# Scores of two attention units back to back in every second slot

## The edit

The scores S of units 2j and 2j+1 stand in slot 2j, one directly behind the other; slot 2j+1 has none. The transposes T come three slots behind the slot of their own number and not four. All lists have a new order, the lags of most words change, and other units' copies C are on ScalarE (`PT_ON_ACT`, `REST_ON_ACT`). What is computed, and by which instructions, stays the same.

```diff
-ORDERS = ({"PE": ("S T PV2- | S T Q2 | S T | S T Q3 | S T PV3- | S XT0+ T | S WO0- T WO1- | S T WO2- XT1+ | S T "
-                  "PV0 | S T WO3- | S T | S T XT2+ XT3+ | S T PV1 | S T Q0+ | S T | S T Q1+"),
-           "ACT": ("C E PV2- | C E | C E | C Q2 Q3 E | C PV3- XT0+ E | C E | C XT1+ E | C E | C E | C E | PV0 C E "
-                   "| C XT2+ XT3+ E | C PV1 E | C E | Q0+ C E | C Q1+ E"),
-           "DVE": ("R B0 M K B1 C | R B2 M K C | R B3 A Q1 M K C | R N0 N1 PV2- M K N2 N3 C | R M K C Q2 | R Q3 M "
-                   "K C | R PV3- M K XT0+ C | R M K C | R WO0- WO1- M K C | WO2- R M K C | R XT1+ M K C | R M K C "
-                   "| PV0 R WO3- M K XT2+ C | R M K C | R XT3+ M K C | R PV1 M K Q0+ C"),
-           "POOL": ("U ADD | U ADD | D U ADD | U ADD | U ADD | U ADD | P0 U ADD | P1 U ADD | P2 U ADD | P3 U ADD | "
+ORDERS = ({"PE": ("S0 S1 T | Q2 T | S2 S3 T Q3 | PV3- T | S4 S5 T | WO0- T | S6 S7 WO1- T XT0+ WO2- | XT1+ T XT2+ "
+                  "PV0 | S8 S9 T WO3- | T | S10 S11 T XT3+ PV1 | T | S12 S13 T Q0+ | T | S14 S15 T Q1+ | T PV2"),
+           "ACT": ("C E | PV2- Q2 C E | C E Q3 | PV3- C E | C E | C E | XT0+ XT1+ C E | XT2+ C E | C E | PV0 C E | "
+                   "C E | XT3+ C E | PV1 C E | Q0+ C E | C E Q1+ | C E"),
+           "DVE": ("B0 R M Q1 C K | R M C B1 K | R M C B2 PV2- Q2 K | R M C B3 A K | R M C Q3 N0 PV3- K | R M N1 C "
+                   "N2 K | R M C N3 K WO0- | R M WO1- C XT0+ WO2- XT1+ K | R M XT2+ C K | R M C K | R M C PV0 K "
+                   "WO3- | R M C K | R M C XT3+ K | R M C PV1 K | R M C K | R M C Q0+ K"),
+           "POOL": ("U ADD | U ADD | U ADD | U ADD D | U ADD | U ADD | U ADD | P0 U P1 ADD | P2 P3 U ADD | U ADD | "
                     "U ADD | U ADD | U ADD | U ADD | U ADD | U ADD")},
-          {"PE": ("S T PV2- | S T Q2 | S T | S T Q3 PV3- | S T XT0+ | S T WO0- WO1- WO2- | S T XT1+ WO3- | S T | S "
-                  "XT2+ T PV0 | S T | S T | S T XT3+ | S T PV1 | S T Q0+ | S T | S T Q1+"),
-           "ACT": ("C E PV2- | C E Q2 | C E | C E Q3 PV3- | C E XT0+ | C XT1+ E | C E | C E | C XT2+ E PV0 | C E | "
-                   "C E | C XT3+ E | C E | C PV1 E Q0+ | C E | C Q1+ E"),
-           "DVE": ("C B0 R B1 M B2 | C Q1 R M | C B3 A PV2- N0 R M | N1 C N2 R Q2 M | C N3 R Q3 M | C PV3- R M "
-                   "XT0+ WO0- | WO1- C WO2- R M | C XT1+ R WO3- M | C R M XT2+ | C R M | C R M | C R M | C PV0 R M "
-                   "| XT3+ C R M | C R M | C PV1 Q0+ R M"),
-           "POOL": ("U | U | D U | U | P0 U | P1 U | U | P2 U | U F | U | U | U | U | U | P3 U | U")})
-LAGS = ({"S": 0, "T": 4, "E": 1, "M": 2, "R": 4, "CA": 4, "CD": 5, "U": 4, "K": 1, "ADD": 1},
-        {"S": 0, "T": 4, "E": 0, "M": 0, "R": 2, "CA": 4, "CD": 5, "U": 2})
-
-PT_ON_ACT = ((4, 6, 7, 8, 9, 10, 11, 12, 13, 14, 15), (0, 3, 8, 9, 10, 11, 12, 13, 14))
-REST_ON_ACT = ((1, 2, 3), (0, 1, 2, 3))
+          {"PE": ("S0 S1 T Q2 | T | S2 S3 T Q3 PV3- | T | S4 S5 T WO0- WO1- XT0+ | T WO2- | S6 S7 T WO3- PV0 | T | "
+                  "S8 S9 T XT1+ | T XT2+ | S10 S11 T XT3+ | T PV1 | S12 S13 T Q0+ | T | S14 S15 T Q1+ | PV2 T"),
+           "ACT": ("E C | E C Q2 | E C | E Q3 PV3- C XT0+ | E C | E C | E C | E PV0 C | E C XT1+ | E XT2+ C | E C "
+                   "XT3+ | E C PV1 | E C | E C Q0+ | E C Q1+ | E C PV2"),
+           "DVE": ("B0 Q0 M B1 B2 Q1 B3 A R C | M PV2- R C | M N0 R C | M R C | M Q2 R Q3 C N1 | PV3- M N2 R C N3 "
+                   "| M WO0- WO1- R C XT0+ | M WO2- R C | M WO3- R C | M PV0 R C | M R C | M XT1+ XT2+ R C | M "
+                   "XT3+ R C | M R C | M R PV1 C | M R C"),
+           "POOL": ("U | U D | U | U | U | U | U | P0 U P1 | U P2 P3 | U F | U | U | U | U | U | U")})
+LAGS = ({"S": 0, "T": 3, "E": 1, "M": 2, "R": 3, "CA": 3, "CD": 4, "U": 3, "K": 0, "ADD": 1},
+        {"S": 0, "T": 3, "E": 0, "M": 1, "R": 2, "CA": 3, "CD": 4, "U": 3})
+
+PT_ON_ACT = ((0, 1, 2, 5, 6, 7, 11, 14, 15), (0, 3, 4, 8, 12, 15))
+REST_ON_ACT = ((1, 2), (1, 2))
...
-VALUES_FIRST = {2: [("V", 0)], 4: [("VR", 0), ("V", 1)], 5: [("VR", 1)]}
+VALUES_FIRST = {3: [("V", 0)], 4: [("VR", 0)], 5: [("V", 1), ("VR", 1)]}
...
-            name = word.rstrip("+-").rstrip("0123")
+            name = word.rstrip("+-").rstrip("0123456789")
...
                     if name == "S":
+                        u = i
                         if live(kind, u):
```

## The program it belongs to

```python
q = split_heads((layernorm(x) @ Wq.T + bq) * scale)
k = split_heads(ctx @ Wk.T + bk)
v = split_heads(ctx @ Wv.T + bv)
attn = clip(einsum('bhtd,bhsd->bhts', q, k), -50000, 50000) + mask
attn = softmax(attn, axis=-1)
out = einsum('bhts,bhsd->bhtd', attn, v)
x = x + tanh(g) * (out @ Wo.T + bo)
```

## Where the time went without the edit

| what | before |
|---|---|
| time, median of 3 runs | 1448.59 us (1447.29 to 1451.82) |
| the profiled execution, its own time | 1446.69 us |
| its span | 1444.8 us |
| TensorE matmuls busy | 1299.3 us (90%) |
| VectorE busy | 1027.7 us (71%) |
| ScalarE busy | 858.5 us (59%) |
| GpSimd busy | 734.8 us (51%) |

### Its profile

How to read it: one execution, slowest core, us unless ns; L and a number is a source line. 1 busy time by engine, 2 the same in 40 slices (tenths; PEclk the granted TensorE clock), 3 DMA queues, 4 the chain that set the end, 5 groups by cost and what they waited for, 6 DMA issues and landing times. The chain is left out here.

```text
span 1444.8 us, 23956 instructions
## 1 busy us (share of the span) xinstructions
PE 1299.3 (90%) x7343; PEld 840.9 (58%) x7343; DVE 1027.7 (71%) x2001; ACT 858.5 (59%) x2772; POOL 734.8 (51%) x856
## 2 busy tenths in 40 slices
PE   4779999999999978997999999999997779999998
PEld 2546666666666647775666666666665534444443
DVE  6568788788788736665666767767758557787767
ACT  3266867768668722112668667677683246665874
POOL 2488889888898715642556545555445200004000
PEclk8889999999999979999999999999998889999999
DMA  8001000000000120000000000000012055556892
GB/s 320 1 1 59 1 0 1 1 1 1 2 0 0 37 83 23 2 0 8 30 1 1 0 1 1 1 2 1 0 39 79 1 217 239 235 240 261 333 360 101
DMA packets 31005, 96.93 MB, mean 67 GB/s; under 512 B 3140, under 2 KB 4292, under 8 KB 26820
## 3 DMA queue, kind: packets, MB, share of 16 engines
q1 hardware_dynamic: 29904, 95.65, 17.5%
q10 hardware_dynamic: 1012, 0.17, 0.1%
HBM read 58.06 MB, written 37.75 MB: 66 GB/s over the span
## 5 line engine op out<-in xcount | busy, mean ns | idle before, releaser
L582 POOL TENSOR_TENSOR soft<-soft,rec 128x512 f32<-128x512 f32 x256 | 267.1, 1043 | 0.0
L713 ACT ACTIVATE soft<-soft,nmax 128x154 f32<-128x154 f32 x512 | 209.3, 414 | 15.2 <-DVE nmax L930 15.1
L587 POOL TENSOR_TENSOR soft<-soft,mask_add 128x616 f32<-128x616 f32 x128 | 181.7, 1419 | 63.6 <-DVE soft L919 63.0
L713 ACT ACTIVATE soft<-ps,nmax 128x154 f32<-128x154 f32 x512 | 193.0, 404 | 32.5 <-DVE nmax L930 27.9
L580 POOL TENSOR_TENSOR pn_rem<-soft,rec 128x104 f32<-128x104 f32 x256 | 93.8, 366 | 213.9 <-DVE rec L938 213.5
L1276 PE MATMUL ps<-ident,soft 128*128 128x128 f32 x1024 | 159.4, 280 | 0.0
L698 ACT ACTIVATE xt_hi<-ps 128x512 fp32r<-128x512 f32 x80 | 46.4, 600 | 183.1 <-PE ps L1161 183.1
L930 DVE TENSOR_REDUCE nmax<-ps 128x4 f32<-128x616 f32 x128 | 100.7, 787 | 65.4 <-PE ps L1172 64.9
L727 ACT ACTIVATE pT<-ps 128x512 f32<-128x512 f32 x160 | 95.4, 596 | 79.8 <-PE ps L1192 46.4
L574 POOL TENSOR_TENSOR X<-X,bo_row 128x512 f32<-128x512 f32 (+1 forms) x96 | 122.5, 1290 | 38.6 <-DVE xn L889 19.4
L930 DVE TENSOR_REDUCE nmax<-soft 128x4 f32<-128x616 f32 x128 | 101.0, 789 | 50.7 <-POOL soft L587 47.9
(11 more groups left out here) (243 smaller groups left out, 3169.4 us busy)
## 6 DMA issues: line engine op xcount, KB each, us to landing
h_spill<-hx SPq DMA_DIRECT2D x56, 512.0 KB, 2.7
xq_t<-h_spill SPq DMA_DIRECT2D x16, 1024.0 KB, 7.3
raw<-h_spill SPq DMA_DIRECT2D x12, 1024.0 KB, 7.4
out<-X SPq DMA_DIRECT2D x7, 1024.0 KB, 7.7
X<-x_in SPq DMA_DIRECT2D x1, 4096.0 KB, 22.9
raw<-w SPq DMA_DIRECT2D x4, 1024.0 KB, 8.2
pT<-WkT SPq DMA_DIRECT2D x2, 1024.0 KB, 8.0
X<-x_in SPq DMA_DIRECT2D x2, 1024.0 KB, 14.3
```

What stands on the lines that cost most here:

```text
L582: pool.tensor_tensor(pr[:, slot, :, 0:P], pr[:, slot, :, 0:P], r.broadcast_to([P, HPG, P]), ALU.mult).then_inc(pn_done, 1)
L587: pool.tensor_tensor(pr[:, slot, :, :], pr[:, slot, :, :], mask_add[:, b, None, :].broadcast_to([P, HPG, KEYS]), ALU.add).then_inc(masked, 1)
L713: i = act.activation(pr[:, k % PR_BUFS, h, :], src, ACT.Exp, bias=nmax[:, k % 2, h:h + 1], accum_out=rsum[:, k % PR_BUFS, h:h + 1])
```

## A guess before measuring

TensorE was taken to bound both attention layers: 37 us saved by 128 joined pairs, less 5 us of new waits, gives 32 us, so 1448.6 becomes 1416 us, with 1393 to 1443 us holding it 8 times in 10.

## Timing with the edit

| what | before | after |
|---|---|---|
| median | 1448.67 us (1447.29 to 1451.82, 4 runs) | 1414.01 us (1412.75 to 1415.16, 4 runs) |
| the profiled execution, its own time / span | 1446.69 / 1444.8 us | 1415.16 / 1413.4 us |
| TensorE matmuls busy | 1299.3 us | 1273.7 us |
| VectorE busy | 1027.7 us | 1072.9 us |
| ScalarE busy | 858.5 us | 835.5 us |

A forecast was written before the change was run, and what follows sets the result against it.

The forecast's parts named there:

- TensorE sets the pace: Both attention layers: TensorE's matmuls cover 153.1 of 160 us in layer 0, so time taken out should mostly come off the end.
- the one for GpSimd's normalisation: Layer 0: TensorE's largest wait for GpSimd's normalisation sums to only 13.2 us in the whole layer.
- a joined pair saves about 0.29 us: TensorE's score borders: 0.08 us lost entering, 0.21 us inside the block; 128 pairs save 37 us.
- 5 us go to new waits: Charge of 5 us: second scores need a bank still held, the lag falls to three slots, GpSimd has little slack.
- 93% was forecast: GpSimd in layer 0, busy 143.3 of 160 us before, comes to about 93%, so TensorE's light slot pairs wait for it.
- The copies that changed their engine: Copies of transposed probabilities only move between ScalarE and VectorE; no instruction added or removed, no separate cost charged.
- The strongest way to the other side: Each pair's transposes wait 0.4 us more: 51 us back against 37 saved, near 1463 us; chance of slower by over 0.3%: 0.13.

## Afterwards

### Why the prediction was right

The main cause of the 34.7 us is that 128 of the 256 blocks of 64-row scores now stand directly behind another such block, so that 128 borders between them and full-height matmuls are gone from TensorE's stream. With one transpose put between the two scores of each pair, and nothing else changed, the kernel took 1454.62 us instead of 1414.01: 38.5 us by the ratios, 40.6 by the medians.

Point by point:

- That TensorE sets the pace, so that what leaves its stream comes off the end. Held: its matmuls cover 151.2 of 160 us in a stretch of layer 0 after the change, where it was 153.1 before, and all its waits up to the quantised feed-forward sum to 99 us, where it was 102. The 38.3 us of busy time that the parted pairs put back came back in full. The prediction showed of the waits in layer 0 only the one for GpSimd's normalisation, 13.2 us; the one for ScalarE's copies of the probabilities was longer, 15.2 us.
- That a joined pair saves about 0.29 us, and 128 pairs 37 us. It held for the total, and as a mean only. After the change the two units take 1.04 us where they took 0.63 us each, and one entry behind an output product, 0.08 us, is saved: 0.30 us. The steady steps show 0.20 us for a pair in layer 0 (56.0 to 54.4 us) and 0.34 in layer 1 (55.7 to 53.0). The kernel with the parted pairs gives 38.5 us over 128 pairs, 0.30 again, but this agrees better than it should: there the second scores stand behind transposes, where the entry costs 0.17 us (scores start 0.53 us after the four transposes, an output product 0.36 us after them), and a row without a wait shows 0.41 us for a pair. So that run shows the cause and its rough size, and not the 0.30 us. The Trainium skill says in TensorEngine Tiling (Array Packing), Key Properties, that "Changing tiling mode (not just tile) drains the TensorE"; the trace agrees, with 0.31 us from the last full-height matmul to the first score where neighbours stand 0.23 us apart, and 0.23 us out of the block where its own step is 0.14.
- That 5 us go to new waits: at the score bank, and where TensorE waits for GpSimd. This was a judgement and not a sum, and it hit its places in part. The waits at the bank rose by 7.7 us: from 0.4 to 4.0 us for the clamp of layer 0, from 6.3 to 10.4 us for the exponentials of layer 1. GpSimd, busy for 92% of the stretch (93% was forecast), held TensorE up for 1.0 us in five steady steps of layer 0. The copies that changed their engine, which the prediction put at nothing, did bring a wait: products of PV in layer 0 waited 9.5 us for ScalarE's copies, where it was 1.3. Other waits fell by more.
- A stall outside the steady steps, not forecast. In the second step of layer 1 GpSimd waited 7.4 us for ScalarE's copy of the upper half of the output weights, subtracted for 4.5 us, and only then normalised the unit that TensorE's next transpose wanted. TensorE stood for 3.9 us, and the granted clock was 0.66 in the window of 10 us with the stall's end. With that copy two slots earlier, and nothing else changed, the kernel took 1406.37 us, 7.6 less, and the step 53.0 us and not 60.9. That the shorter lag made the stall possible is read from the lists, and no run tested it by itself.
- Also not forecast, and of opposite signs: the first step of layer 0 became 11.0 us shorter (74.1 to 63.1), where eight pairs account for 2.4 us. Its granted clock rose from 0.86 to 0.95, and a wait of 5.6 us for the queries' lower half is gone. This gain belongs to the new lists and not to the joining: with the pairs parted the step took 63.3 us, and with pairs in the old lists 73.3 us. On the other side, 4.6 us were lost between the last scores of layer 1 and the feed-forward (46.8 to 51.4), of which 2.7 are there with the pairs parted too. That 1416 came so close to 1414 is in part luck: 8.6 us that nobody had forecast stand against the 7.6 and the 4.6.
- The strongest way to the other side: the shorter lag makes transposes wait, 1463 us. It did not happen, but the danger was larger than it was put. Pairs alone, in the old lists, took 1563.52 us, as TensorE waited 67.2 us for the exponentials of the unit ahead of the pair to leave the score bank in layer 1. Single scores in the new lists took 1560.00 us, as VectorE waited 155.4 us for scores. The prediction took for granted that the new lists fit the pairs; the lists are half of the change, and the runs show that only the two together give the gain.

What stays open is which words of the old lists stop the pairs. Putting ScalarE's exponentials ahead of its copies in layer 1 did not help: 1585.52 us.

### What to carry to other kernels

Where TensorE sets the pace and alternates between matmuls of full height and row-tiled ones, count the borders: here each pair joined saved about 0.3 us, as the start-to-start distances of six rows had said (0.20 us in the steady steps of layer 0, 0.34 in those of layer 1). Read the price behind each kind of matmul that stands ahead: an entry cost 0.08 us behind an output product and 0.17 behind transposes. The joining has a second half: all engines' lists must follow. Pairs in the old lists and single scores in the new ones each made this kernel 8% slower. When a lag is shortened, look for the one-off jobs outside the steady step, too; one of 4.5 us cost 7.6 us, and moving its input two slots ahead gave them back.

### What the runs showed of the hardware

TensorE's stall of 3.9 us lies in a window of 10 us (710 to 720) whose granted clock is 0.66, between the two levels, where the window before it was at 1.00; with the stall gone the same window was at 1.00, and the whole gain of 7.6 us was about twice the stall. The drop is paid for beside the stall that came ahead of it.
